# A graph network kernel: 127 edges in each sorted tile in place of 128

**Trace summary.** How to read it: one execution, slowest core, us unless ns; L and a number is a source line. 1 busy time by engine, 2 the same in 40 slices (tenths; PEclk the granted TensorE clock), 3 DMA queues, 4 the chain that set the end, 5 groups by cost and what they waited for, 6 DMA issues and landing times. The chain is left out here.

```text
span 17808.2 us, 278833 instructions
## 1 busy us (share of the span) xinstructions
PE 12813.9 (72%) x66958; PEld 9647.9 (54%) x66958; DVE 9818.6 (55%) x20096; ACT 6540.2 (37%) x20075; POOL 12603.0 (71%) x13236
## 2 busy tenths in 40 slices
PE   5777777766899999999799999999963333333335
PEld 3555555554666666666466666666643333333332
DVE  7554444444566666666366666666634444444443
ACT  0222222222566666666366666666620000000000
POOL 3777777777777777777377777777737777777772
PEclk7555555555666666666666666666655555555555
DMA  1222222222333333333622222222262222222225
GB/s 62 81 84 86 86 86 86 86 86 77 54 53 53 52 53 53 53 53 53 84 50 50 49 50 50 50 50 50 50 65 61 61 61 61 61 61 61 61 60 50
DMA packets 2041412, 1109.15 MB, mean 62 GB/s; under 512 B 1738942, under 2 KB 1912400, under 8 KB 2037648
## 3 DMA queue, kind: packets, MB, share of 16 engines
q0 software_dynamic: 474288, 561.20, 16.2%
q1 hardware_dynamic: 1567044, 547.00, 14.2%
HBM read 755.67 MB, written 351.12 MB: 62 GB/s over the span
## 5 line engine op out<-in xcount | busy, mean ns | idle before, releaser
L982 POOL DMA_INDIRECT xs_c<-table,at_c x6656 | 6282.7, 944 | 2326.9 <-issue 1991.3
L1060 PE MATMUL ps<-w_part_c,hid_c 97*128 97x320 bf16 x19968 | 4657.5, 408 | 632.4 <-DVE prod_c L1107 602.2
L1316 POOL DMA_INDIRECT ys<-table,at x3328 | 3164.9, 951 | 1256.1 <-issue 898.1
L627 POOL DMA_INDIRECT rec_sorted<-rec,to x3125 | 3027.1, 969 | 1049.5 <-issue 945.1
L1060 PEld LDWEIGHTS ps<-w_part_c,hid_c 97*128 97x128 bf16 x19968 | 2495.5, 130 | 2195.1 <-DVE prod_c L1107 684.2
L1107 DVE TENSOR_TENSOR prod_c<-ps,xs_c 128x640 f32<-128x640 f32 x3328 | 2606.5, 820 | 1611.7 <-DMA xs_c<-table,at_c 1274.3
L1359 PE MATMUL ps<-msg,owns 128*128 128x16 f32 x6656 | 1558.9, 375 | 2680.6 <-ACT sums_sb L1343 2643.6
L1359 PEld LDWEIGHTS ps<-msg,owns 128*128 128x128 f32 x6656 | 1481.9, 328 | 2758.5 <-ACT sums_sb L1343 1392.1
L1072 PEld LDWEIGHTS ps<-msg_c,owns_c 128*128 128x128 f32 x13312 | 2362.7, 261 | 410.2 <-DVE msg_c L1122 124.5
L1115 DVE TENSOR_REDUCE msg_c<-prod_c 128x40 f32<-128x640 f32 (+1 forms) x3328 | 2555.5, 810 | 0.0
L1072 PE MATMUL ps<-msg_c,owns_c 128*128 128x29 f32 (+1 forms) x13312 | 2271.4, 314 | 145.6 <-DVE msg_c L1122 90.1
(11 more groups left out here) (230 smaller groups left out, 10477.8 us busy)
## 6 DMA issues: line engine op xcount, KB each, us to landing
recs_c<-rec_sorted SPq DMA_DIRECT2D x3328, 85.0 KB
xs_c<-table,at_c POOLq DMA_INDIRECT x6656
in<-in_ea SPq DMA_DIRECT2D x125, 600.0 KB
ys<-table,at POOLq DMA_INDIRECT x3328
rec_sorted<-rec,to POOLq DMA_INDIRECT x3125
part<-sums SPq DMA_DIRECT2D x16, 1664.0 KB
sums<-sums_c SPq DMA_DIRECT2D x832, 29.0 KB
part<-sums SPq DMA_DIRECT2D x8, 3016.0 KB
```

The source lines that it names most:

```text
L627: nc.gpsimd.indirect_dma_start(out=rec_rows, out_offset=bass.IndirectOffsetOnAxis(ap=to[:, s, k:k + 1], axis=0), in_=rec[:, s, k, :], in_o ...
L982: nc.gpsimd.indirect_dma_start(out=xs[:, slot, t, :], out_offset=None, in_=tab_d, in_offset=bass.IndirectOffsetOnAxis(ap=at[:, slot, t:t + ...
L1060: last = nc.tensor.matmul(ps[:, 2 + t, 0:320], hid[:, n[1] % 2, t, part // 2, :], w_part[:, part, :], start=(part == 0), stop=(part == 2))
L1316: nc.gpsimd.indirect_dma_start(out=ys[:, slot, t, :], out_offset=None, in_=tab_d, in_offset=bass.IndirectOffsetOnAxis(ap=at[:, slot, t:t + ...
```

**Old kernel.**

| what | before |
|---|---|
| time, median of 3 | 17806.18 us |
| profiled execution, its span | 17808.2 us |
| mean granted TensorE clock | 0.602 |
| TensorE matmuls busy | 12813.9 us (72%) |
| GpSimd busy | 12603.0 us (71%) |
| VectorE busy | 9818.6 us (55%) |
| ScalarE busy | 6540.2 us (37%) |

**Task.**

```python
def _edge_weights(edge_attr, w1, b1, w2, b2):
    return jax.nn.relu(edge_attr @ w1 + b1) @ w2 + b2

# pass 0: x = node_attr[dst]
msg_s = jnp.einsum('ei,eij->ej', x, wa) * inv
msg_v = jnp.einsum('ei,eij,ec->ejc', x, wb, sh1) * inv
out = _seg_mean(concat([msg_s, msg_v]), src, N)      # then normalised: s0, v0
# pass 1: s = s0[dst], v = v0[dst]
path_a = jnp.einsum('ei,eij->ej', s, wa)
path_b = jnp.einsum('eic,ec,eij->ej', v, sh1, wb) * float(1.0 / np.sqrt(3.0))
node1 = _seg_mean((path_a + path_b) * float(1.0 / np.sqrt(NS + NV)), src, N)
# pass 2: x_j = node_features[dst]
m = silu(jnp.einsum('ei,ej,ijh->eh', x_j, edge_attr_e3nn, W_msg_tp) * norm_msg_tp)
agg = jax.ops.segment_sum(m @ W_msg_lin * norm_lin, row, num_segments=n_nodes)
```

**Patch.** A tile holds 127 edges. Partition 127 of the buffers is set once, before a pass, to a record that adds nothing, and is then left alone. The gathers name 127 rows. Direct loads and stores of records and of their compact form are each split into two, of 112 and 15 partitions. The scatters of the sort keep 128 rows; their targets follow the new tile size. Units are ceil(400000/254) + 100 = 1675 in place of 1663, so the groups become 840.

```diff
+T = 127
+ROWS = (slice(0, 112), slice(112, T))
...
-    units = -(-E // (P * UNIT)) + B
+    units = -(-E // (T * UNIT)) + B
...
-    rec_d = nc.dram_tensor("rec_sorted", (G, GU, P, UNIT * REC), F32, kind="Internal").ap()
-    cmp_d = nc.dram_tensor("cmp_sorted", (G, P, GROUP * CMP), F32, kind="Internal").ap()
+    rec_d = nc.dram_tensor("rec_sorted", (G, GU, T, UNIT * REC), F32, kind="Internal").ap()
+    cmp_d = nc.dram_tensor("cmp_sorted", (G, T, GROUP * CMP), F32, kind="Internal").ap()
...
                     for u in range(GU):
-                        sp.dma_start(recs[:, slot, u * UNIT:(u + 1) * UNIT, :],
-                                     of_group[u, :, :, layer * SMALL:layer * SMALL + READ]).then_inc(rec_in[slot], 16)
+                        for cut in ROWS:
+                            sp.dma_start(recs[cut, slot, u * UNIT:(u + 1) * UNIT, :],
+                                         of_group[u, cut, :, layer * SMALL:layer * SMALL + READ]).then_inc(rec_in[slot], 16)
...
                     for t in range(GROUP):
                         nc.gpsimd.indirect_dma_start(
-                            out=xs[:, slot, t, :], out_offset=None, in_=tab_d,
-                            in_offset=bass.IndirectOffsetOnAxis(ap=at[:, slot, t:t + 1], axis=0))\
+                            out=xs[0:T, slot, t, :], out_offset=None, in_=tab_d,
+                            in_offset=bass.IndirectOffsetOnAxis(ap=at[0:T, slot, t:t + 1], axis=0))\
                           .then_inc(xs_in[slot], 16)
...
+            link(nc.vector.memset(recs[96:P, :, :, :], 0.0))
+            nc.vector.memset(xs[96:P, :, :, :], 0.0)
+            nc.vector.memset(recs[96:P, :, :, nlo:nlo + 1], 1.0)
...
-                            out=ys[:, slot, t, :], out_offset=None, in_=tab_d,
-                            in_offset=bass.IndirectOffsetOnAxis(ap=at[:, slot, t:t + 1], axis=0))\
+                            out=ys[0:T, slot, t, :], out_offset=None, in_=tab_d,
+                            in_offset=bass.IndirectOffsetOnAxis(ap=at[0:T, slot, t:t + 1], axis=0))\
                           .then_inc(ys_in[slot], 16)
```

More of the change, by code:

```diff
@@ L97, in gnn @@
     chunks += [C - even] if C > even else []
-    LAST = G * GU * UNIT * P - E - B * UNIT * P + P
-    assert UNIT == 2 and LAST >= P and B <= P
-    rec_d = nc.dram_tensor("rec_sorted", (G, GU, P, UNIT * REC), F32, kind="Internal").ap()
-    cmp_d = nc.dram_tensor("cmp_sorted", (G, P, GROUP * CMP), F32, kind="Internal").ap()
+    LAST = -(-(G * GU * UNIT * T - E - B * UNIT * T + T) // P) * P
+    assert UNIT == 2 and LAST >= P and B <= T
+    rec_d = nc.dram_tensor("rec_sorted", (G, GU, T, UNIT * REC), F32, kind="Internal").ap()
+    cmp_d = nc.dram_tensor("cmp_sorted", (G, T, GROUP * CMP), F32, kind="Internal").ap()
     sum0_d = nc.dram_tensor("sums0", (G, P, GU * F0), F32, kind="Internal").ap()
@@ L187, in write_pads @@
                     out=rec_d.rearrange("g u p (j f) -> (g u p j) f", f=2 * REC),
-                    out_offset=bass.IndirectOffsetOnAxis(ap=pad_to[:, b:b + 1], axis=0),
-                    in_=pad[:, :, :].rearrange("p j f -> p (j f)"), in_offset=None).then_inc(pads_out, 16)
+                    out_offset=bass.IndirectOffsetOnAxis(ap=pad_to[0:T, b:b + 1], axis=0),
+                    in_=pad[0:T, :, :].rearrange("p j f -> p (j f)"), in_offset=None).then_inc(pads_out, 16)
             prep = ExitStack()
@@ L232, in _ @@
                     sp.wait_ge(fill_ready, 2)
-                    rec_f = rec_d.rearrange("g u p (j f) -> (g u p j) f", f=REC)[G * GU * UNIT * P - LAST:, :]
+                    rec_f = rec_d.rearrange("g u p (j f) -> (g u p j) f", f=REC)[G * GU * UNIT * T - LAST:, :]
                     sp.dma_start(rec_f.rearrange("(r p) x -> p r x", p=P), pad[:, 0, :].unsqueeze(1)
@@ L256, in _ @@
                                    allow_small_or_imprecise_dtypes=True)
-                    nc.gpsimd.iota(spares[:, :], pattern=[[0, 1]], base=0, channel_multiplier=P,
+                    nc.gpsimd.iota(spares[:, :], pattern=[[0, 1]], base=0, channel_multiplier=T,
                                    allow_small_or_imprecise_dtypes=True)
@@ L433, in _ @@
                     link(nc.vector.tensor_tensor(nb[:, 0:1], f1[0:B, C - 1:C], f0[0:B, C - 1:C], ALU.add))
-                    link(nc.vector.tensor_scalar(nb[:, 1:2], nb[:, 0:1], float(UNIT * P - 1), 1.0 / (UNIT * P),
+                    link(nc.vector.tensor_scalar(nb[:, 1:2], nb[:, 0:1], UNIT * T - 0.5, 1.0 / (UNIT * T),
                                                  ALU.add, ALU.mult))
@@ L444, in _ @@
                     floor_of(nb[:, 0:1], nb[:, 4:5], nbi[:, :], nb[:, 2:3])
-                    link(nc.vector.scalar_tensor_tensor(out=ends[:, 1:2], in0=nb[:, 3:4], scalar=float(P),
+                    link(nc.vector.scalar_tensor_tensor(out=ends[:, 1:2], in0=nb[:, 3:4], scalar=float(T),
                                                         in1=nb[:, 0:1], op0=ALU.mult, op1=ALU.subtract))
-                    link(nc.vector.scalar_tensor_tensor(out=ends[:, 0:1], in0=ps[0:B, 7, 64:65], scalar=float(P),
+                    link(nc.vector.scalar_tensor_tensor(out=ends[:, 0:1], in0=ps[0:B, 7, 64:65], scalar=float(T),
                                                         in1=nb[:, 0:1], op0=ALU.mult, op1=ALU.add))
@@ L450, in _ @@
                     dve.wait_ge(ends_on_pe, 1)
-                    link(nc.vector.tensor_scalar(nb[:, 4:5], ps[0:B, 7, 65:66], float(P), None, ALU.mult))
+                    link(nc.vector.tensor_scalar(nb[:, 4:5], ps[0:B, 7, 65:66], float(T), None, ALU.mult))
                     link(nc.vector.tensor_tensor(nb[:, 4:5], nb[:, 4:5], ps[0:B, 7, 66:67], ALU.subtract))
@@ L464, in _ @@
                     nc.vector.tensor_scalar(pad_to[:, :], pad_f[:, :], order[:, 0:1], None, ALU.add).then_inc(pads_placed, 1)
-                    link(nc.vector.tensor_scalar(nb[:, 0:1], ps[0:B, 7, 64:65], float(UNIT * P), None, ALU.mult))
+                    link(nc.vector.tensor_scalar(nb[:, 0:1], ps[0:B, 7, 64:65], float(UNIT * T), None, ALU.mult))
                     link(nc.vector.tensor_copy(span[:, 0:B], ps[0:K, 7, 128:128 + B]))
@@ L942, in _ @@
             sp.dma_start(w32[HID:2 * HID + 1, :], w2).then_inc(w_in, 16)
-            sp.wait_ge(w_link, 5)
+            sp.wait_ge(w_link, 6)
             sp.dma_start(w_part[HID:2 * HID, 2, :], w_part[HID:2 * HID, 0, :]).then_inc(w_ready, 16)
+            sp.wait_ge(ones_set, 1)
             def step(n):
@@ L958, in step @@
                     sp.wait_ge(comp_ready, count(n, 2))
-                    sp.dma_start(sh.cmp_d[bass.ds(index(n, 2), 1)].rearrange("o p x -> p (o x)"),
-                                 comp[:, slot].rearrange("p t f -> p (t f)")).then_inc(comp_out[slot], 16)
+                    for cut in ROWS:
+                        sp.dma_start(sh.cmp_d[bass.ds(index(n, 2), 1)].rearrange("o p x -> p (o x)")[cut, :],
+                                     comp[cut, slot].rearrange("p t f -> p (t f)")).then_inc(comp_out[slot], 16)
                 if exists(n, -3, G):
@@ L968, in _ @@
                 if layer == 0:
-                    sp.wait_ge(comp_out[k], 16 * (G // RING))
+                    sp.wait_ge(comp_out[k], 16 * len(ROWS) * (G // RING))
                 sp.wait_ge(sums_out[k], 16 * (G // RING))
@@ L973, in _ @@
         def _(pool):
+            pool.wait_ge(ones_set, 1)
             def step(n):
@@ L994, in step @@
                     slot = moved(n, 3)[1]
-                    act.wait_ge(rec_in[slot], used(n, 3, 16 * GU))
+                    act.wait_ge(rec_in[slot], used(n, 3, 16 * GU * len(ROWS)))
                     if exists(n, -1, G):
@@ L998, in step @@
                         if layer == 0:
-                            act.wait_ge(comp_out[slot], used(n, -1))
+                            act.wait_ge(comp_out[slot], used(n, -1, 16 * len(ROWS)))
                     fields = recs[:, slot, :, (1 - layer) * SMALL:(1 - layer) * SMALL + CMP]
@@ L1034, in _ @@
         def _(pe):
-            pe.wait_ge(w_link, 5)
+            pe.wait_ge(w_link, 6)
             pe.wait_ge(w_ready, 16)
@@ L1040, in step @@
                     slot, half = moved(n, 1)[1], (n[1] + 1) % 2
-                    pe.wait_ge(rec_in[slot], used(n, 1, 16 * GU))
+                    pe.wait_ge(rec_in[slot], used(n, 1, 16 * GU * len(ROWS)))
                     if exists(n, -1, G):
@@ L1078, in _ @@
         def _(dve):
+            nlo = (1 - layer) * SMALL + C_NLO
+            link = Linker(dve, w_link)
+            link(nc.vector.memset(recs[96:P, :, :, :], 0.0))
+            nc.vector.memset(xs[96:P, :, :, :], 0.0)
+            nc.vector.memset(recs[96:P, :, :, nlo:nlo + 1], 1.0)
             nc.vector.memset(hid[:, :, :, :, :], 1.0)
             nc.vector.memset(msg[:, :, :, :], 1.0).then_inc(ones_set, 1)
-            link = Linker(dve, w_link)
             dve.wait_ge(w_in, 32)
@@ L1282, in pass_2 @@
```

(18 more changed lines are left out.)

**Outcome.** The kernel now needs 92.6% more time.

The changed kernel takes 34,289.18 us (median of 4 runs, 34,287.7 to 34,292.49) against 17,807.06 us before: 1.9258 times as long, 95% interval 1.923 to 1.9285. The profiled execution has a span of 34,288.3 us.

The account below looks back on a forecast made before the run. GpSimd's gathers were taken to bound all three passes: 10,080 x 1.13 = 11,390 us in place of 12,480, 1090 us less, plus some 20 us in the reductions, gave 16,740 us, range 15,500 to 17,990.

Parts of the forecast that it names:

- What bounds the kernel: All three passes: GpSimd's gathers start 1.25 us apart with nothing awaited, 12,480 us in all for 9984 gathers.
- The step that failed: Gathers of all passes: 127 rows use fewer queues, two queues' worth falls away, 0.83 us each, 1090 us less.
- 59 ns per queue: Gathers on GpSimd: 944 ns divided by 16 queues, taken as the describing cost of each queue.
- The other side: Gathers: 127 rows cost what 128 do, 96 more gathers add 120 us, so 17,930 us; chance of slower 0.34.
- rows piled on one engine: Gathers: rows gather on one DMA engine and land later; called worse than 17,930 us, no size or own chance.
- The direct loads: Loads of records: doubled in number, issued by SyncE and hidden, no time added.
- The 20 us set aside for more groups in the reductions: Reductions: eight further groups, 840 in place of 832, cost some 20 us.

**Why the prediction was wrong.**

The prediction forecast 16,740 us from 17,806; the kernel took 34,289. The main cause of the outcome is that describing a gather of 127 rows takes GpSimd 2.55 us in place of 0.94, as all its rows are queued on one DMA engine, and GpSimd is the engine that bounds all three passes: with the row count of the gathers alone put back to 128, everything else left as changed, the kernel took 18,843 us, so 15,447 of the 16,482 us lost are theirs.

- **What bounds the kernel** was read rightly. It said that gathers starting every 1.25 us, with nothing awaited, set the pace of the passes. The loss is the growth of that interval to 2.852 us, 10,080 times.
- **The step that failed** is that an uneven gather goes to fewer queues and is therefore cheaper to describe, about 59 ns per queue saved, so 0.83 us in place of 0.94. Measured were 2.55 us. Fewer queues is right, but not the number: the forecast dropped two of 16, while 127 is prime and all its rows go to one DMA engine. The price is the other way. Runs with other counts measured 935 ns for 7 rows per engine (112 rows), 944 for 8 (128), 981 for 8 (120 rows on 15 engines), 996 for 9 (126), 1290 for 31 (124), 1667 for 61 (122), 2362 for 113 and 2548 for 127. From 996 to 2548 that is 13.2 ns for each row of the longest queue, on top of some 880 ns; the other uneven counts fall within 20 ns of that line, and the two counts that use all 16 engines lie some 40 ns below it. What counts is the length of the longest queue, and fewer queues save nothing: the packet records show that the engines without rows get as many pieces of 4 bytes as the longest queue has rows. The 59 ns per queue was a division of 944 by 16 that no row supported: every indirect DMA in the trace of before had 128 rows, so the split between a fixed part and a part per row could not be read there.
- **The other side.** The text priced a gather that costs as much as before, 17,930 us, and named rows piled on one engine as worse, with no price. That was the case that came, and the cost was not the later landing it spoke of but GpSimd's own time.
- **The direct loads** were said to be issued by SyncE and to hide. In the changed kernel they do, at 11.4 us per group. With gathers of 128 rows they do not: the first pass then took 4808 us in place of 4154 from first to last gather, ScalarE waiting for records while SyncE issued without a wait. That SyncE held that pass is argued from these waits; no run put the loads back alone. So the change would have lost even with gathers at their old price: that kernel took 5.7% longer than before, some 300 us of it for the pad scatters named below.
- **Left out of the sum**: the 100 scatters of pad records lost their 128th row too and went from 960 to 2547 ns, and GpSimd paused among them for 169 us, as it seems until its queue had drained. The first gather started 299 us later. The 20 us set aside for more groups in the reductions did not come: the stretches between and behind the passes took 32 us less.

The Trainium skill gives the share by division: DMA: Bandwidth & Descriptors, "Why a DMA increments its semaphore by 16 and not by 1", takes the largest k up to 16 that divides the slowest dimension of both sides, and names 127 partitions as a case of one engine, with an exception for some direct copies issued by GpSimd. The trace agrees for these gathers: in the third pass the 16 packets with the rows of a gather started 14 ns apart before the change and now follow each other, 156 ns apart.

**What to carry to other kernels.**

Give an indirect DMA a row count that is a multiple of 16, and if rows have to be left out, leave out 16 of them or mask them; one row less made each gather 2.7 times as long. It is a count without a divisor near 16 that is dear: 120 rows on 15 engines and 126 on 14 cost only 4 to 6% more than 128, 113 rows 2.5 times as much. When a kernel is bound by the engine that describes its transfers, measure one transfer of the new shape before a price is put on it: a trace in which all transfers have one shape can't tell a fixed cost from a cost per row. A split of direct loads to get round such a count costs issue time on another queue: here SyncE issued seven direct DMAs per group for 4.85 us in place of four for 2.09, which is hidden behind gathers at 11.4 us per group. When the gathers took 5.0 us per group, the pass with these seven issues took 5.7, and the waits point to SyncE.

**What was not expected of the hardware.**

The engines without rows are not idle: each gets as many descriptors as the one with the rows, pieces of 4 bytes, 15 x 127 of them for one gather here. They take DMA time as well: in the first pass the packets of 252 and 256 bytes took 0.68 and 0.64 us on the mean, while one of 512 bytes in rows took 0.12 us before. In that pass the DMA engines were busy 55% of the time while they moved 26 GB/s; before it was 32% at 54 GB/s.
